# Attention kernel on eight cores: how the projection units are cut into the steps of the attention loop

**Trace summary.** One profiled execution on the slowest core, in us unless ns is written; L12 is line 12 of the kernel. 1 busy time (PEld: TensorE's weight loads), 2 busy tenths in 40 slices (PEclk: granted clock), 3 DMA queues, 4 the chain that ended last, 5 costly groups with the idle time before them and its releaser, 6 DMA issues.

```text
span 2305.6 us, 51038 instructions; the slowest of 8 cores (2292.4 to 2305.6 us)
## 1 busy us (share of the span) xinstructions
PE 1990.1 (86%) x17328; PEld 1183.0 (51%) x17328; DVE 1204.6 (52%) x1783; ACT 1712.2 (74%) x2062; POOL 335.7 (15%) x420
## 2 busy tenths in 40 slices
PE   4779989999999999999888876797989798988875
PEld 3556656565665656655333444364545455454533
DVE  4743333333433333334121965959595968686770
ACT  3669989999999999999998364655656656656541
POOL 2011020110202011020121410002021212021222
PEclk9999999999999999999999988899999999999988
DMA  7431030310303111010466750135353535352556
GB/s 174 140 50 41 11 68 6 47 36 11 68 11 54 29 18 48 11 39 10 63 103 65 251 183 10 42 97 182 106 195 107 194 113 180 105 193 83 192 165 219
DMA packets 160371, 214.62 MB, mean 93 GB/s; under 512 B 80048, under 2 KB 82096, under 8 KB 160128
## 3 DMA queue, kind: packets, MB, share of 16 engines
q1 hardware_dynamic: 107344, 160.76, 22.1%
q0 software_dynamic: 52784, 50.59, 12.0%
HBM read 206.56 MB, written 29.49 MB: 102 GB/s over the span
## 4 chain that ended last, share of the span: by engine, by line
PE 44%; ACT 22%; issue 13%; DVE 10%; DMA 6%; DVEq 3%; POOLq 1%; ACTq 1%; SPq 0%; POOL 0%
ACT Ab L669 19%; PE pf L1046 11%; PE pf L562 9%; PE pf L554 5%; PE pf L517 4%; PE pf L532 3%; PE pf L1199 3%; PE pf L1136 2%; PE pf L1131 2%; DMA ring<-s_fw 2%; DMA dn<-Ssum 1%; PE pf L1116 1%; ACT T L1302 1%; PE pf L1128 1%; PE pf L1134 1%
## 5 line engine op out<-in xcount | busy, mean ns | idle before, releaser
L669 ACT ACTIVATE Ab<-pf,nshift 128x1024 bf16<-128x1024 f32 x1024 | 1060.5, 1123 | 55.6 <-PE pf L554 21.4
L562 PE MATMUL pf<-Ab,Vp 64*128 64x512 bf16 x4096 | 641.0, 377 | 5.0 <-DVE Ssum L752 0.6
L554 PE MATMUL pf<-Qp,Kp 64*128 64x512 bf16 x2048 | 404.1, 378 | 58.9 <-ACT Ab L669 53.1
L1302 ACT ACTIVATE T<-pf 128x512 f32<-128x512 f32 x480 | 262.1, 604 | 107.0 <-PE pf L1136 41.5
L562 PEld LDWEIGHTS pf<-Ab,Vp 64*128 64x128 bf16 x4096 | 240.5, 93 | 113.2 <-issue 97.9
L554 PEld LDWEIGHTS pf<-Qp,Kp 64*128 64x128 bf16 x2048 | 123.3, 93 | 269.1 <-issue 216.9
L517 PE MATMUL pf<-XnT,wkq 64*128 64x256 bf16 x3072 | 234.2, 271 | 18.0 <-ACT XnT L646 7.5
L517 PEld LDWEIGHTS pf<-XnT,wkq 64*128 64x128 bf16 x3072 | 167.0, 94 | 77.2 <-issue 30.6
L1199 PE MATMUL pf<-ring,hrT 128*128 128x512 bf16 x512 | 139.2, 398 | 44.5 <-DMA ring<-s_fw 43.4
L532 PE MATMUL pf<-wv,XnT 64*128 64x256 bf16 x2048 | 157.5, 278 | 2.8 <-PE pf L532 2.5
L1131 PE MATMUL pf<-CW,HL 128*128 128x512 bf16 x480 | 143.0, 409 | 18.6 <-ACT T L1302 17.3
(11 more groups left out here) (227 smaller groups left out, 2793.6 us busy)
## 6 DMA issues: line engine op xcount, KB each, us to landing
ring<-s_fw SPq DMA_DIRECT2D x384, 256.0 KB, 4.6
xt<-xb SPq DMA_DIRECT2D x32, 512.0 KB, 5.2
f2f<-fw POOLq DMA_DIRECT2D x32, 256.0 KB, 3.4
rb<-s_rc SPq DMA_DIRECT2D x64, 128.0 KB, 2.8
hx<-xb SPq DMA_DIRECT2D x16, 512.0 KB, 5.7
s_x<-hx SPq DMA_DIRECT2D x16, 512.0 KB, 3.6
XI<-s_x SPq DMA_DIRECT2D x16, 512.0 KB, 4.4
XB<-s_x POOLq DMA_DIRECT2D x16, 512.0 KB, 6.0
```

Of the source, the lines that this page charges most:

```text
L554: mm = t.matmul(bank(2 * (p % 2) + a), Kp[j % 2][64 * a:64 * a + 64, kt * 128:(kt + 1) * 128], Qp[j % 2][64 * a:64 * a + 64, qb * 512:(qb ...
L562: mm = t.matmul(bank(4 + a), Vpw[64 * r:64 * r + 64, j % 4, kt, 64 * a:64 * a + 128], Abuf[p % 4][64 * r:64 * r + 64, a * 512:(a + 1) * 51 ...
L669: a.activation(out=Abuf[p % 4], in_=bank(2 * (p % 2), 2), func=AF.Exp, scale=0.125, bias=nshift[:, p // 32:p // 32 + 1]).then_inc(sem["a_e ...
L1302: a.activation(out=TS[slot][:, hf * 512:(hf + 1) * 512], in_=bank(n % 4), func=func) \
```

**Timings so far.**

| what | value |
|---|---|
| time of the three executions (the one with the profile has none listed apart from these) | 2317.98, 2310.18, 2312.79 us |
| span of the profiled execution, slowest core | 2305.6 us |
| spans of the 8 cores | 2292.4 to 2305.6 us |
| PE busy | 1990.1 us, 86% |
| ACT busy | 1712.2 us, 74% |
| DVE busy | 1204.6 us, 52% |
| attention exponentials (L669), 1024 | 1060.5 us busy, 55.6 us idle before |

**Task.**

```python
qkv = jnp.einsum('bsd,ed->bse', x, qkv_w) + qkv_b
q, k, v = heads of qkv
scores = jnp.einsum('bhqe,bhke->bhqk', q, k) * scale
attn = jax.nn.softmax(scores, axis=-1)
out = jnp.einsum('bhqk,bhke->bhqe', attn, v)
```

**Modification.** K and Q units go from four steps of four pairs to five steps of 3, 3, 4, 3 and 3. V units go from three steps of 5, 6 and 5 pairs to four steps of 4. The free step behind a K, Q or V unit is dropped, the one behind a norm stays, so a unit with its free step occupies as many steps as before (5 and 4). A span is still moved on by one step where it would fall on a multiple of 32.

```diff
     def spread(j):
         at_step = 1
         for n in range(first_of[8 + j], first_of[9 + j]):
-            cuts = {"K": (0, 4, 8, 12, 16), "Q": (0, 4, 8, 12, 16), "V": (0, 5, 11, 16)}.get(units[n][0], (0, 1))
+            cuts = {"K": (0, 3, 6, 10, 13, 16), "Q": (0, 3, 6, 10, 13, 16), "V": (0, 4, 8, 12, 16)} \
+                .get(units[n][0], (0, 1))
             for k0, k1 in zip(cuts, cuts[1:]):
                 if at_step % 32 == 0:
                     at_step += 1
                 fed[j, at_step] = (n, k0, k1)
                 at_step += 1
-            if units[n][0] not in ("WK", "WQ", "WV"):
+            if units[n][0] in ("NK", "NQ"):
                 at_step += 1
         assert at_step <= 128, at_step
```

**Estimate beforehand.** ScalarE was taken to nearly set the attention stage's pace, TensorE close behind. To 2313 us it added 17 us (15 us net idle time over 48 value units, 2 us collisions): 2330 us, range 2304 to 2350 us.

**After the run.** Run time went up by 2.5%.

The kernel after took 2360 to 2374 us where the kernel before took 2308 to 2318 us: a ratio of 1.0249, with a 95% interval of 1.0223 to 1.0275, so about 57 us slower. The comparison uses executions in which no die ran at a lower clock than the other. The prediction was 2330 us with a range of 2304 to 2350 us.

A forecast was written before the change was run, and what follows sets the result against it.

The forecast's parts named there:

- the next unit would wait for VectorE's copy: Attention stage, shared pair of banks: free about 1.1 us after the last pair, with only 0.65 us of values and scores between.
- the wait at 0.45 us behind each unit: TensorE in the attention stage: stalls about 0.45 us behind each K, Q and V unit once the free step is dropped.
- even cuts would give back 0.15 us per value unit: V units of 5, 6 and 5 pairs: overfull steps explain at most 0.3 us a unit; even cuts return about 0.15 us.
- The step that failed: K, V, norm sequence: scores can be only some 0.4 us late before ScalarE idles, so 0.45 us of new idle time.
- its own totals: Sequence of 11 steps: TensorE 10.8 us of work and 0.9 us of stalls, 11.7 us, against ScalarE's 11.4 us.
- ScalarE's pace: Attention stage: 259 exponentials in 280 us with 11.5 us idle, so one costs about 1.037 us.
- 0.3 us was forecast: Net loss per sequence: 0.45 us of idle time less 0.15 us given back, times 48 value units, 15 us.
- where no values are made, slack swallows the stall: Attention stretches without V units: the stall behind a unit adds no time.
- The 2 us for collisions of these waits with VectorE's copies of the attention sums: Attention stage: the new bank waits meeting VectorE's copies of the attention sums add 2 us.
- The rival in which ScalarE's ready scores hide the stalls: Attention stage: queued scores hide all stalls, even steps return 0.3 us per value unit, 2299 us; faster by over 0.3%: 0.14.

**Why the kernel became slower, and where the prediction missed.**

The main cause is a new wait of TensorE. All projection units accumulate in the same two PSUM banks, and VectorE's copy out of them ends 1.04 us after a unit's last product pair was issued (502.86 to 503.90 us in the trace after, 507.73 to 508.77 us for a V unit). With the free step behind each K, Q and V unit, a step without product pairs, that copy ran beside two steps of attention work. Without it only one step's values and scores, 0.65 us, stand between, and TensorE stood for 0.51 us behind a K unit and 0.65 us behind a V unit. With the banks freed early and everything else of the change kept, the attention stage took 1086.1 us instead of 1153.3 us; the same edit in the kernel before changed nothing (1098.6 against 1097.4 us). So the waits cost 67 us and the even cuts give back 12.5 us. That leaves 55 us, and the stage grew by 56 us.

Below, a step is one tile's scores, exponentials and values, and a sequence is the 11 steps over which one K unit, one V unit and one norm are spread. Step by step of the prediction:

- The prediction said that the next unit would wait for VectorE's copy, since the gap left is 0.65 us and the banks come free after 1.1 us. That held. It put the wait at 0.45 us behind each unit. It measured 0.51 us behind K and 0.65 us behind V. TensorE starts only some time after the copy ends, 0.15 us (503.90 to 504.05) behind K and 0.26 us (508.77 to 509.03) behind V, and the prediction left that time out. It also left out 0.25 us behind a norm. That wait does not lengthen its own stretch: from a norm to the next K unit 2.05 us passed before (median of 70), with TensorE waiting for ScalarE, and 1.87 us after. It keeps TensorE from making up there what it lost behind K and V.
- The prediction said that even cuts would give back 0.15 us per value unit, 7 us in all. With the waits behind K, Q and V taken away in both kernels they gave back 12.5 us. The sign was right and the size low.
- The step that failed is how much of the stalls reaches the time. The prediction took 0.45 us of new idle time per sequence out of 0.9 us of stalls, although its own totals, 11.7 us for TensorE against 11.4 us for ScalarE, give 0.3 us, and left the rest to slack. The same cuts with the banks freed early took 11.38 us per sequence instead of 12.47 us: the waits cost 1.09 us, 52 us over 48 sequences where 22 us were forecast. That edit had shortened the stalls by 0.52, 0.60 and 0.12 us behind K, V and norm, 1.24 us together, so nearly all of them reached the time.
- Two terms behind that step were mis-sized. The stalls made 0.51 + 0.65 + 0.25 = 1.41 us instead of 0.9. And the slack rests on ScalarE's pace, "one costs about (280 - 11.5) / 259 = 1.037 us", which gave 11 steps 11.4 us, 0.6 us above TensorE's 10.8 us of work. In the last pair of heads, where little is fed, a step takes 1.01 us on average in every one of these kernels (1.009 to 1.010 us from the traces, away from the first eight steps of a query block; 0.997 us at the median), so 11 steps need 11.1 us and the slack is 0.3 us. The division counted as ScalarE's own work time in which it was already held back by TensorE. The two rows below show how: each group is one stretch of ScalarE with no gap in it, in the kernel before, first in the last pair and then in a fed pair:

```profile
1230.79 20.21 ACT L669 ACTIVATE Ab<-pf,nshift 128x1024 bf16<-128x1024 f32 x20 [1.18 <-PE pf L562]
```

```profile
496.51 4.29 ACT L669 ACTIVATE Ab<-pf,nshift 128x1024 bf16<-128x1024 f32 x4 [0.21 <-PE pf L554]
```

One exponential lasts 1.115 us, so the first stretch has (20.21 - 1.12) / 19 = 1.005 us from start to start and the second (4.29 - 1.12) / 3 = 1.06 us. Consecutive exponentials can overlap by 0.12 us (1.115 - 0.997), and a delay of less than that shows no gap at all. "Busy" there was partly TensorE's pace, 1.09 us for a step with four product pairs. The Trainium skill, ScalarE: Activation LUTs, section "What ACT_TABLE_LOAD costs", puts the overlap of back-to-back activations at about 93 ns; the trace has somewhat more, 118 ns.

- With the measured terms TensorE's side of the sum comes near: 10.8 us of work and 1.41 us of waits make 12.2 us, and the trace shows 12.35 us in one sequence and 12.47 us on average. 12.2 us is 1.1 us above ScalarE's 11.1 us, near the 1.09 us measured, so the prediction's own subtraction gives about the right cost with the right terms. But the two engines' totals are not the whole account: with the banks freed early a sequence took 11.38 us and before the change 11.65 us, both more than either engine needs, and what makes up that difference was not isolated.
- Net of the even cuts a sequence grew by 0.82 us (11.65 to 12.47) where 0.3 us was forecast, or 39 us over 48 value units.
- The prediction said that where no values are made, slack swallows the stall, and put that at nothing. It did not: the 128 steps of the seventh pair of heads, which feed K, Q and norm units only, went from 133.9 to 138.2 us. About 12 us more lie in the first six pairs outside the steady sequences, such as where K units follow each other, at the starts of pairs and at the changes of the query block; they were not split further.
- The 2 us for collisions of these waits with VectorE's copies of the attention sums were not measured apart. TensorE's own waits for those copies grew from 0.6 to 1.5 us on the profiled cores.
- The rival in which ScalarE's ready scores hide the stalls (2299 us) did not come about. Two score buffers can delay a loss, but TensorE, with 12.2 us of work and waits per sequence against ScalarE's 11.1 us, does not catch up.

The direct remedy, letting the next unit write the unused half of each bank while VectorE reads the other half, wasn't tried. The Trainium skill, PSUM — Partial Sum Buffer, section "PSUM bank collisions raise a hardware error", says that two engines must not touch one bank in the same partitions at once even at disjoint columns; no run here shows that.

**What to carry to other kernels.**

A pause in one engine's instruction stream may be the cover for another engine's copy out of a single buffer; before filling it, compare the gap that is left with the time from the last write to the buffer's release. Take the pace of an engine from a stretch in which nothing else limits it, since busy time in a coupled loop also counts waits that the overlap of consecutive instructions hides. Where two engines are within a few per cent of each other, buffers smooth a single late step, but a wait that recurs in every sequence adds to the time almost in full, here 1.09 of 1.24 us.

**What the runs showed of the hardware.**

VectorE takes its instructions in the order of the program, so a slow DMA can become a TensorE stall. After the change one K unit waited for 4.6 us, because VectorE stood in front of its copy in a wait for the rows of sums that a DMA brings:

```profile
315.09 0.20 DVE L759 RECIPROCAL rc<-dn 128x8 f32<-128x8 f32 x1 [9.08 <-DMA dn<-Ssum]
315.21 0.73 DVE L724 TENSOR_SCALAR Kp<-pf,qkvb_pp 128x512 bf16<-128x512 f32 x1
```

```profile
316.09 0.82 PE L518 MATMUL pf<-XnT,wkq 64*128 64x256 bf16 x6 [4.59 <-DVE Kp L724]
```

The kernel before has such events too, 3.9 us at the longest on its slowest core, and core 3, which has no long one in either kernel (0.6 us before, 0.4 us after), lost as much as the others: its stage went from 1095.3 to 1150.7 us. So they aren't the cause of the difference, but they go with the differences between cores: in the kernel before the stage took 1094.1 us on core 1, without such a wait, and 1105.3 us on core 5, which has the 3.9 us. Copying 2 columns out of PSUM took VectorE 0.16 us against 0.75 us for 512 columns, and the banks' release followed that short read.
